# Leaf masks of a tree layer made on VectorE from the masks of the level above

**Profiler page.** How to read it: one execution, slowest core, us unless ns; L and a number is a source line. 1 busy time by engine, 2 the same in 40 slices (tenths; PEclk the granted TensorE clock), 3 DMA queues, 4 the chain that set the end, 5 groups by cost and what they waited for, 6 DMA issues and landing times.

```text
span 1048.5 us, 13091 instructions; the slowest of 8 cores (1043.8 to 1048.5 us)
## 1 busy us (share of the span) xinstructions
PE 982.1 (94%) x5104; PEld 447.8 (43%) x5104; DVE 461.6 (44%) x652; ACT 341.3 (33%) x448; POOL 13.5 (1%) x25
## 2 busy tenths in 40 slices
PE   1699998999999999999969999989999999999998
PEld 0244443444444444444424444434444444444443
DVE  2256655641561263065125566465136306514621
ACT  1144443630540262063004444455125206303410
POOL 4000000000000000000000000000000000000000
PEclk9899998999999999999989999989999999999999
DMA  9999930003101200210273222100220031022011
GB/s 184 182 196 207 194 97 1 1 1 104 57 1 62 100 1 21 101 40 2 80 164 100 79 61 65 36 1 1 65 97 1 21 100 41 1 81 81 1 41 61
DMA packets 23436, 71.47 MB, mean 68 GB/s; under 512 B 2384, under 2 KB 2512, under 8 KB 23376
## 3 DMA queue, kind: packets, MB, share of 16 engines
q1 hardware_dynamic: 14848, 51.76, 15.1%
q0 software_dynamic: 8528, 18.88, 11.6%
HBM read 72.73 MB, written 16.78 MB: 85 GB/s over the span
## 4 chain that ended last, share of the span: by engine, by line
PE 85%; DMA 6%; DVE 3%; ACT 3%; issue 1%; POOL 1%; ACTq 0%; DVEq 0%; SPq 0%; POOLq 0%
PE p L498 20%; PE p L437 19%; PE p L387 11%; PE p L300 10%; PE p L276 10%; PE p L487 9%; DMA s_wv<-wvt 3%; PE p L466 2%; DMA s_x<-x 2%; PE p L249 1%; PE p L407 1%; DMA y<-s_x 1%; PE p L324 1%; DVE s_phi L425 1%; ACT s_msk L416 1%
## 5 line engine op out<-in xcount | busy, mean ns | idle before, releaser
L437 PE MATMUL p<-s_xnt,s_win 128*128 128x512 bf16 x1024 | 231.4, 379 | 8.2 <-ACT s_msk L457 8.2
L498 PE MATMUL p<-s_wout,s_msk 128*128 128x512 bf16 x1024 | 226.2, 379 | 0.0
L437 PEld LDWEIGHTS p<-s_xnt,s_win 128*128 128x128 bf16 x1024 | 99.8, 98 | 130.4 <-issue 11.5
L498 PEld LDWEIGHTS p<-s_wout,s_msk 128*128 128x128 bf16 x1024 | 100.2, 98 | 120.6
L507 DVE TENSOR_TENSOR s_x<-p,s_x 128x1024 f32<-128x1024 f32 x32 | 39.2, 1224 | 245.0 <-PE p L498 245.0
L276 PE MATMUL p<-s_wk,s_xnt 128*128 128x512 bf16 x512 | 122.4, 393 | 17.7 <-DVE s_x L507 10.1
L392 ACT ACTIVATE s_phi<-p,s_bcol 128x512 bf16<-128x512 f32 x64 | 43.7, 683 | 289.0 <-PE p L387 289.0
L300 PE MATMUL p<-s_wv,s_xnt 128*128 128x512 bf16 x512 | 119.4, 385 | 7.1 <-DMA s_wv<-wvt 7.1
L387 PE MATMUL p<-s_xnt,s_wq 128*128 128x512 bf16 x512 | 119.6, 390 | 1.3 <-DVE s_msk L360 1.3
L476 DVE SCALAR_TENSOR_TENSOR s_msk<-p,s_thr,s_msk 128x512 bf16<-128x512 f32 x128 | 90.1, 745 | 69.4 <-PE p L466 64.5
L487 PE MATMUL p<-s_wo,s_phi 128*128 128x512 bf16 x512 | 116.0, 379 | 1.7 <-ACT s_wo L612 1.7
(11 more groups left out here) (52 smaller groups left out, 545.0 us busy)
## 6 DMA issues: line engine op xcount, KB each, us to landing
s_x<-x SPq DMA_DIRECT2D x64, 512.0 KB, 3.8
y<-s_x SPq DMA_DIRECT2D x32, 512.0 KB, 2.7
s_wo<-wot POOLq DMA_DIRECT2D x2, 2048.0 KB, 35.5
s_win<-wint POOLq DMA_DIRECT2D x1, 4096.0 KB, 92.5
s_wout<-woutt POOLq DMA_DIRECT2D x1, 4096.0 KB, 124.8
s_wk<-wkt POOLq DMA_DIRECT2D x8, 256.0 KB, 15.2
s_wv<-wvt POOLq DMA_DIRECT2D x8, 256.0 KB, 29.6
s_wq<-wqt POOLq DMA_DIRECT2D x1, 2048.0 KB, 61.6
```

The source lines that it names most:

```text
L437: i = T.matmul(pp[s][:, 512 * ab:512 * (ab + 1)], s_win[:, 2048 * c + c0:2048 * c + c0 + 128], s_xnt[g][:, 512 * c:512 * (c + 1)], start=( ...
L498: i = T.matmul(pp[s][:, 512 * half:512 * (half + 1)], s_msk[:, 512 * n + 128 * i_:512 * n + 128 * (i_ + 1)], s_wout[:, 1024 * n + 512 * ha ...
```

**Old kernel.**

| | before |
|---|---|
| median of 3 runs | 1048.99 us |
| profiled execution, its own time | 1049.5 us |
| span of its slowest core (core 5) | 1048.5 us |
| mean granted TensorE clock, 8 cores | 0.984 to 0.989 |
| TensorE busy | 982.1 us (94%) |
| VectorE busy | 461.6 us (44%) |
| ScalarE busy | 341.3 us (33%) |
| chain of work that ended last | PE 85%, DMA 6%, DVE 3%, ACT 3% |

**Reference program.**

```python
def _L0_ffn_ref(oldx, W_in, b_in, W_out):     # PAR = 8 trees of 255 nodes, DEPTH = 7
    logits = x @ W_in.T + b_in
    decisions = (logits > 0)...reshape(B, PAR, N_NODES)
    acts = jax.nn.silu(logits).reshape(B, PAR, N_NODES)
    ...
    for d in range(DEPTH):                     # walk from the root to a leaf
        moves = jnp.take_along_axis(decisions, current[..., None], axis=2)[..., 0]
        current = (current - cur_platform) * 2 + moves + next_platform
        dmap = dmap + jax.nn.one_hot(current, N_NODES, dtype=acts.dtype)
    out = (acts * dmap).reshape(B, WIDTH) @ W_out.T

xn = _layernorm(x)
x = x + _L0_attn_ref(xn, ...) + _L0_ffn_ref(xn, ...)   # linear attention, 16 heads of 64
```

**Patch.** The path table keeps only the internal nodes, and `c_mm` issues one matmul in place of two. The nodes are laid out anew: the 64 nodes just above the leaves lie on partitions 0 to 63, the other 63 internal nodes on 64 to 126; the left leaf of each of the 64 on partitions 0 to 63 of the second chunk, the right leaf on 64 to 127. Weights and biases are permuted on the host alike. `c_mask` makes 0/1 masks in a buffer `s_on`: the internal masks by a comparison of the counts; the leaf masks as parent mask times decision, and parent mask minus that; then one multiplication of the activations of both chunks by them.

```diff
+def _chunk_col(node):
+    if node >= NINT:
+        up, right = (node - 1) // 2, node % 2 == 0
+        return 1, up - 63 + (0 if right else 64)
+    return 0, node - 63 if node >= 63 else 64 + node
...
+    s_on = s_xn[1]
...
     def c_mm(p, ev_dec):
         s = take()
         em.wait("T", slot_free[s], ev_dec)
-        for ab in range(2):
-            i = T.matmul(pp[s][:, 512 * ab:512 * (ab + 1)], s_path[:, 128 * ab:128 * (ab + 1)],
-                         s_dec[p % 2], start=True, stop=True)
+        i = T.matmul(pp[s][:, 0:512], s_path, s_dec[p % 2], start=True, stop=True)
         e = em.sig(i, "st")
         dec_free[p % 2] = e
         return s, e
 
+    on_free = [None]
+
     def c_mask(p, s, ev, ev_silu):
-        em.wait("V", ev, ev_silu)
-        for ab in range(2):
-            m = s_msk[:, 1024 * p + 512 * ab:1024 * p + 512 * (ab + 1)]
-            e = em.sig(V.scalar_tensor_tensor(m, pp[s][:, 512 * ab:512 * (ab + 1)],
-                                              s_thr[:, ab:ab + 1], m,
-                                              ALU.is_ge, ALU.mult), "sv")
+        dec = s_dec[p % 2]
+        em.wait("V", ev, on_free[0])
+        e = em.sig(V.tensor_scalar(s_on[:, 0:512], pp[s][:, 0:512], s_thr[:, 0:1], None,
+                                   ALU.is_ge), "sv")
         slot_free[s] = e
+        em.wait("V", e)
+        e = em.sig(V.tensor_tensor(s_on[0:64, 512:1024], s_on[0:64, 0:512], dec[0:64, :],
+                                   ALU.mult), "sv")
+        em.wait("V", e)
+        e = em.sig(V.tensor_tensor(s_on[64:128, 512:1024], s_on[0:64, 0:512],
+                                   s_on[0:64, 512:1024], ALU.subtract), "sv")
+        em.wait("V", e, ev_silu)
+        m = s_msk[:, 1024 * p:1024 * (p + 1)]
+        e = em.sig(V.tensor_tensor(m, m, s_on, ALU.mult), "sv")
+        on_free[0] = e
         return e
```

More of the change, by code:

```diff
@@ L28 @@
 SET_SILU = "silu_and_others"
+def _chunk_col(node):
[3 more added lines that the diff above has]
+    return 0, node - 63 if node >= 63 else 64 + node
 def _path_tables():
[L32 to L35, removed]
+    path = np.zeros((128, 128), dtype=np.float32)
+    thr = np.full((128, 1), -0.5, dtype=np.float32)
+    for node in range(NINT):
+        col = _chunk_col(node)[1]
         n = node
@@ L40, in _path_tables @@
             right = n == 2 * up + 2
-            path[up, ab, col] = 1.0 if right else -1.0
+            path[_chunk_col(up)[1], col] = 1.0 if right else -1.0
             rights += int(right)
             n = up
-        thr[col, ab] = rights - 0.5
-    return path.reshape(128, 256), thr
+        thr[col, 0] = rights - 0.5
+    return path, thr
 class Em:
@@ L117, in build_nc @@
     s_dec = [sb(f"s_dec{i}", 512, BF16) for i in range(2)]
+    s_on = s_xn[1]
     s_ident = sb("s_ident", 128, BF16)
-    s_path = sb("s_path", 256, BF16)
+    s_path = sb("s_path", 128, BF16)
     s_kb = sb("s_kb", 1024, BF16)
     s_bv = sb("s_bv", 512, F32)
-    s_thr = sb("s_thr", 2, F32)
+    s_thr = sb("s_thr", 1, F32)
     s_bcol = sb("s_bcol", 24, F32)
@@ L649, in _prepare @@
     bcol[:, 0:8] = f["L0_attn_bq"].reshape(8, 128).T
[L650 to L657, removed]
+    for node in range(NNODES):
+        ab, col = _chunk_col(node)
+        rows = np.arange(PAR) * NNODES + node
+        wint[:, :, 128 * ab + col] = win[rows].T
+        woutt[:, 128 * ab + col] = wout[:, rows].T
+        bcol[col, 8 + ab:24:2] = bin_[rows]
     woutt[0, 127] = f["L0_attn_bo"]
```

**After the run.** The edit saved 1.2% of the run time.

The kernel after takes 1036.33 us (median of 4 runs, 1035.85 to 1036.55), against 1048.98 us before (4 runs): ratio 0.988, 95% interval 0.9863 to 0.9897, so 12.65 us faster, with an interval of 10.8 to 14.4 us. The prediction was 1036.5 us. Executions in which the cores of one die ran at a lower granted clock (none of these eight, a few of those under the experiments) are left out of all times and ratios.

A forecast was written before the change was run, and what follows sets the result against it. TensorE was taken to bound the tree loop: 64 count matmuls removed, 58 of them gaining 0.216 us each, 12.5 us in all, with VectorE's extra work hidden. Predicted 1036.5 us, range 1033.5 to 1040.5 us.

The forecast's parts named there:

- 58 x 0.216 = 12.5 us: Tree loop on TensorE: time gained by the count matmuls taken out, at 0.216 us each, expected in full.
- 58 and not 64: Six of eight groups: the matmul removed ahead of the third logit block only lengthens its 1.37 us wait, gaining nothing.
- VectorE's new work: Masking a tree on VectorE: from 1.49 us to 2.6 us with waits; a round 4.0 us with memset, 3.5 without.
- The two rows that it named: Profile rows, 290 ns (one-tensor, 512 columns) and 1,226 ns (three operands, 1,024 columns), between which bf16 products were estimated.
- The terms that the forecast listed: VectorE's round: masking 2.6 us, decision 0.75 us, memset 485 ns; put at about 4.0 us.
- 1.2 us of lag against 1.5 us of room: Six groups: VectorE falls back 1.2 us over four memset rounds; activations have 1.5 us to spare, so lag stays hidden.
- The way to slower: Masking's bf16 products at the slow rate: VectorE's round near 5 us, TensorE waits every round, near 1085 us; slower 0.07.
- the saving in the first group of each sequence as full: Tree loops outside the six groups with the table-load wait: no removed matmul was discounted, each counted at 0.216 us.

**Why the prediction was right.**

**The cause.** Apart from one wait in each, TensorE works without a gap through the tree loops, so a matmul taken out of them is time gained: 0.216 us each. The kernel went from 1048.98 to 1036.33 us, 12.65 us, against 58 x 0.216 = 12.5 us forecast. That it is this and nothing else is shown by putting the 64 matmuls back with all the rest of the change kept: the time is that of before, 0.9999 times it (0.999 to 1.0008). And with VectorE's old masking beside a single count matmul per tree (leaf masks not computed) the time is 0.9893 times that of before (0.9878 to 0.9908), no better than the change's own 0.988 (0.9863 to 0.9897): VectorE's 51 us of extra work cost nothing that shows in the time, and 0.2 us in the stages of the traces.

That forecast and measurement agree to 0.15 us is in part luck. The interval of the gain is 10.8 to 14.4 us. The tree loops and output stages of the traces, the only places where a matmul was removed, account for 12.0 us, half a microsecond less than forecast; the other 0.65 us lie in stages that scatter by several us from core to core.

**58 and not 64.** The forecast left out six matmuls because in the six groups that are not the first of a sequence the third logit block (a block is the 16 matmuls that make one tree's logits) waits for the activation of the first tree, behind ScalarE's table load, and so a matmul removed just ahead of it only lengthens the wait. It did: in the slowest core's trace those six waits were 1.37 us each (8.2 us in all) and are 1.59 us each (9.5 us in all), 0.22 us more, one matmul.

**VectorE's new work.** The trace of the kernel before had no two-tensor operation with all operands bf16. The forecast put it, between a one-tensor operation of 290 ns and a three-operand one of 1,226 ns, at 0.42 us for 512 columns and 0.69 us for 1,024; the trace has 417 to 419 ns and 692 ns. The two rows that it named allow far more than that, so nothing in them accounts for so close a hit. Masking a tree, forecast at 2.6 us with its waits, took 2.65 us, and VectorE's round with the memset 3.98 us, forecast at 4.0. The terms that the forecast listed add up to 3.8 us, and without the memset to 3.35, where it said 3.5; the round without memset measured 3.23 us.

**Why a VectorE slower than TensorE does no harm.** Its round of 3.98 us is longer than TensorE's 3.67 us, yet only for a few rounds in a row, and between the activation that frees a PSUM buffer and the matmuls that want it there was time to spare. In five of those six groups this room is 1.56, 1.25 and 0.94 us at the last three logit blocks, 0.3 us less a round, and then the rounds without memset come and it grows again; in the sixth group, where VectorE is held up for 0.36 us, it goes down to 0.59 us. The forecast set 1.2 us of lag against 1.5 us of room, which would have left 0.3 us. The room was right. The lag was counted over four rounds with memset, but only two of them still lie ahead when the room is 1.5 us, so it was 0.6 us; the sum was too careful, to no effect.

**The way to slower was real, its price too high.** The forecast gave 7% to the case that the bf16 products run at the slow rate, with 1085 us. With the same arithmetic written as three-operand operations (1,225 ns for 692 ns, 683 ns for 417 ns) the kernel took 1.020 times the kernel before (one execution), about 1070 us on the scale of 1048.98. With only the last product slow it took 0.998 times the kernel before: 0.53 us more per tree on an engine that is busy half the time eats 10 of the 12.65 us gained. The price was too high because it let TensorE wait in every round: in the six later groups the room was used up only near the end of the loop, and TensorE came more than 0.1 us late only at the last two of the eight logit blocks and at the attention matmuls behind them, 3.1 to 3.5 us a loop.

**What was overlooked and small.** The forecast took the saving in the first group of each sequence as full, 1.5 us in each of those two tree loops. There the loop also folds a weight per tree, whose copy by ScalarE frees a buffer. In the timeline the third logit block starts at 194.09, 0.15 us after the copy of the first folded weight ends at 193.94, where before it followed the matmuls ahead of it without a gap. That leaves 1.36 us, and it is what the loop gained in the second sequence (36.17 to 34.81). In the first sequence it gained 1.05 us (36.17 to 35.12). There VectorE's memset for the seventh tree starts 0.36 us later than in the second sequence, on all eight cores, and the attention matmuls 0.32 us later. With VectorE's old masking beside a single count matmul this delay is absent and the loop takes 34.81 us. So VectorE's new work does cost 0.3 us in one loop, of which the output stage gives 0.1 us back.

**What to carry to other kernels.**

Where one engine runs without gaps, the value of work moved off it is the number of instructions times their spacing in the row (0.216 us here, not the 379 ns that each is long), less those that stand ahead of a wait which stays. The engine that takes the work over is free only while its round, not its share of the span, keeps up: compare the two rounds, count over how many rounds in a row the slower one falls back, and set this against the time between the release of a shared buffer and its next use. And the form of an operation can decide it: the same product took 692 ns as a two-tensor operation and 1,225 ns as a three-operand one, and for the 1,024-column product alone that choice was worth 10 us of 1036.

**What the hardware showed that was not expected.**

- An operation with 64 partitions and 512 bf16 columns took 417 to 419 ns although it read partitions 0 to 63 and, in one of the two cases, wrote 64 to 127: the shift cost nothing.
- Between two dependent VectorE operations about 0.10 us pass (383.31 + 0.42 to 383.83), and 0.17 us ahead of the last product, which waits on a signal of its own engine and may wait on one of ScalarE's.
- In two places of the program, the second tree of the third group and the last tree of the last group, the second mask operation starts 0.46 us after the first one ends, in place of 0.10 us, with the same waits. It does so on all eight cores, and also in the kernels with the count matmuls put back (0.46 us), with the last product slow (0.46 us) and with all products slow (0.47 us). The late memset of the first group is late by the same 0.36 us, in the kernel after and in the one with the count matmuls put back, and in neither of those with slow products. What holds VectorE in these places was not found; the stop goes with the place in the program and not with the core.
